# Image analysis of a spectral convolution: x as the moving operand, two rows on a partition, turns out of PSUM, and x loads begun earlier

### Which function is being tuned?

```python
def dht_2d(x):
    return (fftn(x, axes=(2, 3)).real - fftn(flip(x, axis=(2, 3)), axes=(2, 3)).imag)

x_ht = dht_2d(x)
out_ht[:, :, :20, :20] = compl_mul2d(x_ht[:, :, :20, :20], w1)
y = gaussian_smoothing_4d(dht_2d(out_ht) / (H * W)) * mask
# layer 1: 1x1 conv to 256 channels, 8x8 block rfft2 * fft_filter, 7x7 depthwise, gelu, 1x1 conv
```

### What does the change do?

x now moves and the basis is stationary. A load brings 16 channels of one image (1 MB) with two rows, 1 KB in a piece, on a partition: 64 partitions hold one image, so 8 pairs of channels fill 128. Eight matmuls for each load (64 rows x 64 outputs, 512 columns) fill the four quadrants of the array. VectorE turns the result in 32x32 blocks straight from PSUM to SBUF (two instructions of 512 elements for each load), so that columns stand on partitions for the second matmul, which takes two images; 64 loads take the place of 128. The two shifted bases are dropped: VectorE multiplies by a table (`phase`) as it takes the modes out, and 20 small matmuls against `fold` for every two images turn them to channels. ScalarE keeps only the copies of the turned modes. Seven buffers lie beside the operators' memory: three x loads are issued among the operators' first half, four once the operators' memory is free, ahead of the store of the first half of the operators, for which the stage no longer waits. `w1` is loaded on 128 partitions.

```diff
@@ -69,10 +69,26 @@
     u = np.arange(MODES)
     p = np.arange(H)
     c0, s0 = np.cos(th * np.outer(p, u)), np.sin(th * np.outer(p, u))
-    c1, s1 = np.cos(th * np.outer(p + 1, u)), np.sin(th * np.outer(p + 1, u))
...
+    trig = np.zeros((2, 32, H))
+    trig[0, 0:MODES], trig[1, 0:MODES] = c0.T, s0.T
+    basis_h = np.concatenate([trig.reshape(64, H // 2, 2).transpose(1, 2, 0).reshape(H // 2, 128)] * 2)
+    basis_w = np.zeros((2, 2, 32, 2, 2, 32))
+    for half in range(2):
+        for k in range(2):
+            w = slice(64 * half + 32 * k, 64 * half + 32 * k + 32)
+            basis_w[half, 0, :, k, 0, 0:MODES], basis_w[half, 0, :, k, 1, 0:MODES] = c0[w], s0[w]
+            basis_w[half, 1, :, k, 0, 0:MODES], basis_w[half, 1, :, k, 1, 0:MODES] = -s0[w], c0[w]
+    basis_w = basis_w.reshape(128, 128)
+    angle = th * np.add.outer(u, u)
+    phase, fold = np.zeros((2, 2, 32, MODES)), np.zeros((2, 2, 32, 2, MODES))
+    phase[:, 0, 0:MODES], phase[:, 1, 0:MODES] = 1 - np.sin(angle), -np.cos(angle)
+    for b in range(2):
+        for k in range(2):
...
@@ -158,18 +174,23 @@
                 nc.sbuf_tensor("padded", [128, KC, (B + 2 * R) * CI], F32) as whole:
             padded = whole[0:KP]
-            with nc.sbuf_tensor("region", [128, CI * NM], F32) as region:
-                operators(nc, a, op_d, dc_d, region, win_t, wout_t, wout_at, bias_f, bdw, bdw_all, bout)
+            with nc.sbuf_tensor("region", [128, C * PF + PF * 128], F32) as region, ExitStack() as ctx:
+                space = whole[:].rearrange("p k n -> p (k n)")
+                xin = [(space, region[:, C * PF:])[n >= 3][:, 2048 * (n % 3 if n < 3 else n - 3):][:, 0:2048].rearrange("p (g n) -> p g n", g=8)
+                       for n in range(7)]
+                x_in = [ctx.enter_context(nc.semaphore(f"x_in{n}")) for n in range(7)]
+                op0_stored = ctx.enter_context(nc.semaphore("op0_stored"))
+                operators(nc, a, op_d, dc_d, region, xin, x_in, op0_stored, win_t, wout_t, wout_at, bias_f, bdw, bdw_all, bout)
                 with nc.sbuf_tensor("pair", [128, MODES, MODES, 2, B], F32) as pair:
-                    w1 = region[0:CI].rearrange("i (o m) -> i o m", o=CI)
-                    analyse(nc, a, pair, w1, whole, region, op_d)
+                    w1 = region[:, 0:CI // 2 * NM].rearrange("i (o m) -> i o m", m=NM)
+                    analyse(nc, a, pair, w1, xin, region, op_d, x_in, op0_stored, ctx)
                     mix(nc, pair[0:CI], w1)
                     smooth(nc, a, pair, padded)
...
@@ -226,15 +248,19 @@
+            sp.wait_ge(taps_in[1], 16)
+            for n in range(3):
+                load_x(sp, a, xin, x_in, n)
             for half in range(2):
                 sp.wait_ge(op_kept, 32 * (half + 1))
                 for role in range(2):
                     sp.dma_start(dc_d[role, half:half + 1].rearrange("s c o -> s (c o)"), flat_ops[half][role * PF:role * PF + 1]).then_inc(dc_stored, 16)
                 if half == 1:
+                    for n in range(3, len(xin)):
+                        load_x(sp, a, xin, x_in, n)
                     sp.wait_ge(pix_kept, 32)
                     sp.dma_start(op_d[:, 0].rearrange("p c o -> p (c o)"), flat_ops[0]).then_inc(op0_stored, 16)
             sp.wait_ge(dc_stored, 64)
-            sp.wait_ge(op0_stored, 16)
-def analyse(nc, a, pair, w1, space, region, op_d):
+def analyse(nc, a, pair, w1, xin, region, op_d, x_in, op0_stored, ctx):
...
+    CS = 16
+    NL = CI // CS
+    NX_IN = len(xin)
+    STEPS = B * NL
+    GROUPS = STEPS // 2
+    HM = MODES // 2
...
-        full, pair = pair, pair[0:CI]
+        modes = [sb(f"modes{n}", [128, MODES, CI]) for n in range(2)]
...
+        turned_cols = [sb(f"turned_cols{n}", [128, 2, CS, 32]) for n in range(4)]
+        basis_h = sb("basis_h_sb", [128, 2, 64])
+        basis_w = sb("basis_w_sb", [128, 2, 64])
+        phase = sb("phase_sb", [128, MODES])
+        fold = sb("fold_sb", [128, 2, MODES])
+        col_ps = [own.enter_context(nc.psum_tensor(f"col_ps{i}", [128, CS // 2, 2, 32], F32)) for i in range(4)]
+        xh_ps = [own.enter_context(nc.psum_tensor(f"xh_ps{i}", [128, CS, MODES], F32)) for i in range(2)]
+        raw_ps = [own.enter_context(nc.psum_tensor(f"raw_ps{i}", [CI, HM, 2, MODES], F32)) for i in range(2)]
...
         @block.sync
+            sp.dma_start(basis_h[:], a["basis_h"].rearrange("p (r m) -> p r m", r=2)).then_inc(basis_in, 16)
+            sp.dma_start(basis_w[:], a["basis_w"].rearrange("p (r m) -> p r m", r=2)).then_inc(basis_in, 16)
+            sp.dma_start(phase[:], a["phase"]).then_inc(basis_in, 16)
+            sp.dma_start(fold[:], a["fold"].rearrange("p (b v) -> p b v", b=2)).then_inc(basis_in, 16)
+            for n in range(NX_IN, STEPS):
+                sp.wait_ge(rows_summed, n - NX_IN + 1)
+                load_x(sp, a, xin, x_in, n)
+                if n < NX_IN + PIECES:
                     cs = slice((n - NX_IN) * C // PIECES, (n - NX_IN + 1) * C // PIECES)
                     sp.dma_start(op_d[:, 1, cs].rearrange("p c o -> p (c o)"), ops1[:, cs].rearrange("p c o -> p (c o)"))\
                       .then_inc(op1_stored, 16)
-                if n == 2 * QB * NL:
+                if n == STEPS // 2:
                     sp.wait_ge(op1_stored, 16 * PIECES)
-                    sp.dma_start(w1[:], a["w1"].rearrange("i o u v -> i o (u v)")).then_inc(w1_in, 16)
-            sp.wait_ge(w1_in, 16)
+                    for h in range(2):
+                        sp.dma_start(w1[h * CI:(h + 1) * CI], a["w1"][:, h * CI // 2:(h + 1) * CI // 2].rearrange("i o u v -> i o (u v)"))\
+                          .then_inc(w1_in, 16)
+            sp.wait_ge(w1_in, 32)
+            sp.wait_ge(op0_stored, 16)
         @block.gpsimd
         def _(pool):
+            pool.wait_ge(op0_stored, 16)
             nc.gpsimd.memset(full[CI:128, :, :, 0, :], 0.0).then_inc(zeros_set, 1)
             pool.wait_ge(zeros_set, 1)
...
+            def sum_rows(n):
+                pe.wait_ge(x_in[n % NX_IN], 16 * (n // NX_IN + 1))
+                if n >= 2:
+                    pe.wait_ge(cols_turned, 2 * (n - 1))
+                x = xin[n % NX_IN].rearrange("p g (r w) -> p g r w", r=2)
+                for r in range(2):
+                    for ct in range(2):
+                        for cs in range(2):
+                            rows = slice(64 * cs, 64 * cs + 64)
+                            mm = nc.tensor.matmul(col_ps[2 * (n % 2) + cs][64 * ct:64 * ct + 64].rearrange("m g k w -> m g (k w)"), basis_h[rows, r, :],
+                                                  x[rows, :, r, 64 * ct:64 * ct + 64], start=r == 0, stop=r == 1, skip_group_check=True)
+                mm.then_inc(rows_summed, 1)
+            def sum_cols(n):
+                pe.wait_ge(cols_turned, 4 * (n + 1))
+                if n >= 2:
+                    pe.wait_ge(modes_kept, n - 1)
+                for k in range(2):
+                    for b in range(2):
+                        mm = nc.tensor.matmul(xh_ps[n % 2][64 * b:64 * b + 64], basis_w[:, k, :], turned_cols[(2 * n + b) % 4][:, k, :, 0:MODES],
+                                              start=k == 0, stop=k == 1, skip_group_check=True)
                 mm.then_inc(modes_done, 1)
-            def turn(quad):
-                pe.wait_ge(xh_kept, NL * (quad + 1))
-                for m in range(TURNS):
-                    if TURNS * quad + m >= 2:
-                        pe.wait_ge(raw_kept, TURNS * quad + m - 1)
-                    for i in range(UP):
-                        mm = nc.tensor.transpose(raw_ps[(TURNS * quad + m) % 2][:, i].rearrange("i b v -> i (b v)"),
-                                                 xh[:, :, :, UP * m + i].rearrange("v t i -> v (t i)"), ident[:])
+            def turn(p):
+                pe.wait_ge(modes_kept, NL * (p + 1))
+                for h in range(2):
+                    if p:
+                        pe.wait_ge(raw_kept, 2 * (p - 1) + h + 1)
+                    for i in range(HM):
+                        mm = nc.tensor.matmul(raw_ps[h][:, i].rearrange("i b v -> i (b v)"), modes[p % 2][:, HM * h + i, :],
+                                              fold[:].rearrange("p b v -> p (b v)"), start=True, stop=True)
                     mm.then_inc(raw_done, 1)
...
-        def keep_cols(copy, eng, step, g, kept):
-            for b in range(QB):
-                n = QB * step + b
-                eng.wait_ge(rows_summed, 2 * n + g + 1)
-                if b == 0 and step >= 2:
-                    eng.wait_ge(modes_done, step - 1)
-                copy(cols[:, step % 2, b, 4 * g:4 * g + 4].rearrange("w i k u -> w i (k u)"),
-                     col_ps[2 * (n % 2) + g][:, :, 0:F4]).then_inc(kept, 1)
+            pe.wait_ge(basis_in, 64)
+            for n in range(STEPS):
+                sum_rows(n)
+                if n % 2 == 0 and n >= 2:
+                    sum_cols(n // 2 - 1)
```

(115 more changed lines are left out.)

### What did one profiled run look like?

The page is one execution under the profiler, slowest core; times in us unless marked ns, Lnnn a source line. Parts: engine busy times, 40 slices in busy tenths (PEclk is TensorE's granted clock), DMA queues, the critical chain, the costliest instruction groups (busy, mean ns, idle before and its releaser), DMA issues.

```text
span 2822.3 us, 80908 instructions
## 1 busy us (share of the span) xinstructions
PE 2654.2 (94%) x34900; PEld 2170.4 (77%) x34900; DVE 1361.1 (48%) x1810; ACT 1587.1 (56%) x3308; POOL 669.3 (24%) x713
## 2 busy tenths in 40 slices
PE   8989697889999996899999999999999999999997
PEld 6479597867778775778778778788788787787785
DVE  7212124545547444255455454454555554454555
ACT  0412122345555553767667667667677676676673
POOL 0000000115344444322322222222222222222220
PEclk9999898689999998999999999999999999999999
DMA  2299984027787788756856866856866866866864
GB/s 53 123 335 249 222 238 127 1 82 329 322 339 304 314 356 349 239 181 186 292 183 191 302 184 198 287 176 203 290 187 198 291 190 200 270 198 202 277 194 180
DMA packets 560613, 637.72 MB, mean 226 GB/s; under 512 B 14071, under 2 KB 473570, under 8 KB 541282
## 3 DMA queue, kind: packets, MB, share of 16 engines
q1 hardware_dynamic: 551598, 570.47, 61.7%
q0 software_dynamic: 8672, 62.20, 5.6%
HBM read 380.70 MB, written 251.92 MB: 224 GB/s over the span
## 4 chain that ended last, share of the span: by engine, by line
PE 56%; DMA 3%; DVE 0%; issue 0%; POOL 0%; SPq 0%; ACT 0%; DVEq 0%; ACTq 0%; POOLq 0%
PE z_ps L981 29%; PE z_ps L983 14%; PE out_ps L960 12%; DMA op<-op_scratch 3%; POOL xsh L1016 0%; DVE zt L1069 0%; DVE image L1088 0%; SPq L923 0%; PE z_ps L960 0%; ACT zs L1037 0%; PE out_ps L996 0%; DVEq L880 0%; ACT mid L1046 0%; ACTq L880 0%; DVE mid_out L1113 0%
## 5 line engine op out<-in xcount | busy, mean ns | idle before, releaser
L981 PE MATMUL z_ps<-xsh,op 128*64 128x180 f32 x8192 | 1309.1, 317 | 41.2 <-POOL xsh L1016 40.7
L981 PEld LDWEIGHTS z_ps<-xsh,op 128*64 128x64 f32 x8192 | 1095.9, 136 | 226.0 <-issue 178.7
L983 PE MATMUL z_ps<-xs,op 128*64 128x160 f32 x8192 | 1239.3, 309 | 0.0
L1037 ACT ACTIVATE zs<-z_ps,bdw_all 128x198 f32<-128x198 f32 x2048 | 780.6, 440 | 457.0 <-PE z_ps L983 416.1
L983 PEld LDWEIGHTS z_ps<-xs,op 128*64 128x64 f32 x8192 | 910.7, 136 | 0.2
L1016 POOL COPY xsh<-xs 64x640 f32<-64x640 f32 x512 | 367.9, 720 | 1234.4 <-PE z_ps L983 801.7
L1069 DVE STREAM_TRANSPOSE zt<-zs 128x704 f32<-128x704 f32 x576 | 480.8, 882 | 167.2 <-ACT zs L1037 141.3
L1088 DVE TENSOR_TENSOR image<-out_ps,image 128x704 f32<-128x704 f32 x376 | 292.3, 819 | 459.7 <-PE out_ps L960 459.7
L1014 ACT COPY xsh<-xs 64x640 f32<-64x640 f32 x512 | 371.4, 726 | 65.1 <-DMA op<-op_scratch 52.2
L960 PE MATMUL out_ps<-zt,wout_at 32*64 32x352 f32 x8064 | 364.6, 469 | 7.3 <-DVE image L1088 4.7
L829 DVE TENSOR_TENSOR coef_st<-c_ps,bias_f 128x512 f32<-128x512 f32 x360 | 232.3, 686 | 262.9 <-PE c_ps L767 236.4
(11 more groups left out here) (93 smaller groups left out, 1328.7 us busy)
## 6 DMA issues: line engine op xcount, KB each, us to landing
coef_scratch<-coef_st SPq DMA_DIRECT2D x40, 4096.0 KB, 13.7
xs<-coef_scratch SPq DMA_DIRECT2D x256, 640.0 KB, 4.9
op<-op_scratch SPq DMA_DIRECT2D x256, 512.0 KB, 5.9
padded<-in_x SPq DMA_DIRECT2D x128, 512.0 KB, 5.3
out<-image POOLq DMA_DIRECT2D x56, 1024.0 KB, 7.8
op_scratch<-region SPq DMA_DIRECT2D x16, 512.0 KB, 8.0
out<-image SPq DMA_DIRECT2D x8, 1024.0 KB, 6.6
region<-in_w SPq DMA_DIRECT2D x1, 6400.0 KB, 39.4
```

Source lines behind the costliest of these rows:

```text
L981: nc.tensor.matmul(tile[0:PF, :, ts, :], op[k][:, side, at, :], xsh[unit % SR][:, :, :, c].rearrange("p b g s j -> p b g (s j)"), start=si ...
L983: mm = nc.tensor.matmul(tile[PF:128, :, ts, 0:NJ], op[k][:, side, at, :], xs[k][:, :, :, at], start=side == 0, stop=side == 1, skip_group_ ...
L1037: nc.scalar.activation(zs[u // (UNITS // 2)][:, (u * CB + c) % 32 // 2, :, c % 2], z_ps[bank % 4][:, c % 2 * NCOL:(c % 2 + 1) * NCOL], ACT ...
```

### How long did it take before?

| | before |
|---|---|
| median of 3 executions | 2819.81 us (2815.2 to 2823.67) |
| the profiled execution | 2824.1 us, span 2822.3 us |
| granted TensorE clock, mean | 0.969 |
| busy: PE, PEld, DVE, ACT, POOL | 94%, 77%, 48%, 56%, 24% |
| stages in the trace | operators to about 138 us; analysis matmuls from about 143 to 474 us |
| DMA over the span | 637.72 MB, 226 GB/s |

### Did it help?

Run time went down by 3.1%.

| | before | after |
|---|---|---|
| median of the executions | 2818.84 us (2815.2 to 2823.67) | 2730.47 us (2725.97 to 2737.91) |
| ratio to before, 95% interval | | 0.9686 (0.9665 to 0.9708) |
| span of the profiled execution | 2822.3 us | 2724.2 us |
| matmuls of the analysis, from the first to the end of the last | 145.1 to 473.3 us | 144.3 to 384.9 us |

The change makes the kernel faster by 3.1%, 88 us. The trace has the same 88 us in the analysis alone: it starts where it did and ends 88.4 us sooner. The first matmul of the next stage comes at 401.3 us in place of 489.6 us. (The two profiled spans differ by 98 us; 7 of those arise in the final convolution, which the diff doesn't touch.)

A forecast was written before the change was run, and what follows sets the result against it. The prediction took transfers to bound the changed analysis: 75 MB in 205 to 234 us, against TensorE's 190 us; with start and tail 230 us in place of 331, so 2720 us, range 2680 to 2775 us.

The forecast's parts named there:

- TensorE sets the pace of the analysis before: Analysis of the kernel before, 331 us: TensorE is busy 97 of 100 us at 251 GB/s for most of it.
- the four quadrants of the array overlap: Row sums of the changed analysis: 16 records per load take 2.1 us at most, 64 loads 135 us.
- The rival with no overlap: Row sums: quadrants don't overlap, 7.5 us per load, 480 us in all, kernel about 3020 us; chance of slower 0.05.
- TensorE's and VectorE's terms: Changed analysis: TensorE 190 us for row sums, column sums and turning matmuls; VectorE about 100 us, turns some 610 ns each.
- transfers then set the pace: Changed analysis: 75 MB of transfers bind, 205 us at 365 GB/s or 234 us at 320 GB/s.
- The rate of the transfers: Transfers of the changed analysis: 365 GB/s, as reached where operator stores run too, or 320 GB/s.
- The sum: Changed analysis: 75 MB of transfers plus the start and the tail take 230 us in place of 331, kernel 2720 us.
- The load of w1: Transfers of the analysis: w1 counted as 6.5 MB of the 75 MB, at 365 or 320 GB/s.
- The early loads: Seven of 64 x loads, with the first operator store, move to time in which TensorE is busy with operators.
- The clock: Analysis: if the clock falls while TensorE waits for x, as to 0.86 around w1, some 20 to 40 us is lost.

### Why was the prediction right, and where its sizes were off?

The main cause: the kernel before was held by TensorE's row sums, and behind them by the transfers of x, 512-byte pieces in 512 KB loads. The change lifted both and began the transfers earlier. The analysis fell from 328 us (145.1 to 473.3) to 241 us (144.3 to 384.9), and the kernel from 2818.84 to 2730.47 us. By traces of kernels with one part changed, the relief of TensorE is worth about 39 us of the 88, the longer pieces 33 and the early loads 14.

- **The forecast that TensorE sets the pace of the analysis before held.** With half of the row sums left out and every transfer kept, the kernel before fell from 2820.93 to 2780.57 us, and its x rate rose from 251 to 288 GB/s. (The prediction's 331 us count from about 143 us; the first matmul stands at 145.1, which makes 328.)
- **The forecast that the four quadrants of the array overlap held.** A 512-column record over the full array took 29.9/64 = 467 ns in the operators; over a quadrant the pace was 129.3/1024 = 126 ns, 3.7 times faster. The Trainium skill, "TensorEngine Tiling (Array Packing)", section Key Properties, says that different tiles can execute matmuls in parallel; this case's trace agrees, by the same 3.7. The rival with no overlap (480 us of row sums, a kernel of 3020 us) is out by the same number.
- **TensorE's and VectorE's terms held within 7 us each.** 135 + 35 + 20 us were forecast for row sums, column sums and turns, and 129.3, 42.0 and 20.2 were measured; about 100 us on VectorE, and 105.3, as a turn took 83.8/128 = 655 ns and not 610.
- **The forecast that transfers then set the pace held.** With half of its row sums left out the changed kernel took 2731.31 us, the same time, at the same 348 GB/s. TensorE busy for 92% of a stretch looked like a limit and wasn't one.
- **The rate of the transfers came out right in part by luck.** The sum took 320 to 365 GB/s. Its 365 came from a stretch of the kernel before in which 512-byte x loads ran together with 512 KB operator stores, and it carried that figure over without pricing the length of the pieces. With 1 KB pieces x alone moved at 348 GB/s. With every 1 MB load split into two of 512 KB with 512-byte pieces, the same kernel moved x at 287 GB/s, below the whole range of the sum, and took 2761.68 us. So about 33 us of the analysis' gain of 88 hang on two rows being on one partition, a term that the sum doesn't have. The piece and the size of a load changed together in that run; that the piece is the cause is argued from the DMA engines, which were full in both kernels and took 32.5 ns for a packet of 512 bytes and 50.4 ns for one of 1 KB.
- **The load of w1 was undersized.** At 365 GB/s its 6.5 MB would take 18 us. Of its two halves, issued 3 us apart, one landed after 26.5 us and the other after 39.5, and from 262 to 283 us, with TensorE idle throughout, 193 GB/s moved. TensorE's longest wait for x in the changed kernel, 29.1 us, is this one; in the kernel before it was 27.8 us, behind one transfer that landed after 39.4 us. Filling 128 partitions with two transfers shortened nothing that the traces show. Each single transfer still covers 64 partitions, as before; one over all 128 was not tried, and why this load is slow stays open.
- **The early loads were oversized.** Seven loads are 7.3 MB, 21 us at 348 GB/s. With the early transfers taken back the analysis ended 14.0 us later (2748.42 us in all). In the changed kernel the seven buffers were full, and 0 GB/s moved from 144 to 148 us: the first matmul came only at 144.3 us, when the last small table had landed, and the next load waits for a free buffer and was issued at 148.05 us. With the early transfers taken back the queue started on x at 141.57 us. Not waiting for the store of the operators' first half gained nothing that shows: with the wait put back the analysis issued its first table load at 139.74 us, against 140.12.
- **The clock cost little.** The prediction feared 20 to 40 us if the clock fell during waits. It was granted at 0.50 from 144 to 148 us and during the wait for `w1`, when TensorE was idle, and at 1.00 from 300 to 370 us. At 0.50 the 16 records of the first load took 3.69 us, and 1.95 us at 1.00 later; at the start, where the queue stood waiting for them, that is some 2 us. After `w1` the transfers moved at 348 GB/s from 290 us on, so there it cost nothing that shows.
- **The sum.** 230 us were taken for the analysis, 241 measured; 2720 us forecast, 2730 measured, inside the range. From 148 to 374 us the transfers moved 331 GB/s on average; these 226 us, about 4 before them and 11 after them are the 241.

### What carries over to other kernels?

When an engine and the transfers are both near their limits, the engine's busy share, 92% here, doesn't name the one that binds: take away half of its work and see if the time moves. Before carrying a transfer rate from one stretch to another, look at what pieces it was made of, and price a longer contiguous piece as a term of its own. Early loads are worth only as much as the queue keeps running: once the buffers are full and nobody frees them, the time is lost again.

### What did the runs show of the hardware?

x loads moved at 287 to 288 GB/s with 512-byte pieces (in loads of 512 KB) in two kernels with different matmuls, and at 348 with 1 KB pieces (in loads of 1 MB) in three. The Trainium skill, "DMA: Bandwidth & Descriptors", section Specifications, puts the least transfer for line rate at 512 bytes or more. If a piece counts as a transfer, this case's runs differ, since 1 KB pieces ran 21% faster than 512-byte pieces, and the measurement decides. For 16 DMA engines the two rates make 16 x 512/288 = 28.4 ns and 16 x 1024/348 = 47.1 ns a piece. An estimate from these two numbers, if the size of the loads plays no part: 18.7 ns for each 512 bytes, and about 9.7 ns for the piece itself. Two numbers give these two and leave none to check them by.
